# One core, hybrid of deformable convolution, attention and routed MLP: step tables per kind of image, image 0 raised without a DMA, q/k and routing projections on two row halves

**Profile.** One profiled execution on the slowest core, in us unless ns is written; L12 is line 12 of the kernel. 1 busy time (PEld: TensorE's weight loads), 2 busy tenths in 40 slices (PEclk: granted clock), 3 DMA queues, 4 the chain that ended last, 5 costly groups with the idle time before them and its releaser, 6 DMA issues. The chain is left out here.

```text
span 541.6 us, 13979 instructions
## 1 busy us (share of the span) xinstructions
PE 435.6 (80%) x5841; PEld 320.4 (59%) x5841; DVE 325.3 (60%) x478; ACT 298.0 (55%) x544; POOL 152.0 (28%) x121
## 2 busy tenths in 40 slices
PE   1316897799999999999999999998996678317485
PEld 0102674477777677777767767775774556317264
DVE  2215676677887788788778878868757423204034
ACT  1113563767777777777777777777664435012200
POOL 4130018006334612633451263405124020211000
PEclk9955698799999999999999999999999857755579
DMA  9359979966787787677878767875800000009307
GB/s 224 78 131 234 210 190 203 205 155 139 171 191 168 171 191 179 143 169 179 177 171 201 186 135 171 186 171 131 198 11 1 1 9 4 1 13 212 133 2 155
DMA packets 33645, 75.82 MB, mean 140 GB/s; under 512 B 22312, under 2 KB 25257, under 8 KB 27241
## 3 DMA queue, kind: packets, MB, share of 16 engines
q1 hardware_dynamic: 28698, 72.90, 58.5%
q10 hardware_dynamic: 4880, 1.98, 1.4%
HBM read 64.70 MB, written 7.01 MB: 132 GB/s over the span
## 5 line engine op out<-in xcount | busy, mean ns | idle before, releaser
L823 DVE TENSOR_TENSOR wring<-stage 96x640 f32<-96x640 f32 x192 | 158.4, 864 | 30.9 <-ACT stage L639 27.5
L995 PE MATMUL psum<-wring,zring 96*64 96x160 f32 (+4 forms) x1728 | 130.2, 295 | 7.3 <-DVE wring L823 7.3
L995 PEld LDWEIGHTS psum<-wring,zring 96*64 96x64 f32 x1728 | 106.0, 141 | 27.4 <-issue 24.0
L785 DVE TENSOR_REDUCE negmax<-psum 128x1 f32<-128x128 f32 (+3 forms) x64 | 48.5, 757 | 65.9 <-PE psum L848 65.8
L962 PE MATMUL psum<-kern,img 64*32 64x192 f32 x1536 | 59.6, 348 | 13.8 <-ACT zring L646 13.6
L646 ACT ACTIVATE zring<-psum 96x768 f32<-96x768 f32 x64 | 51.4, 802 | 26.4 <-PE psum L962 24.9
L672 ACT ACTIVATE pT<-psum 128x512 f32<-128x512 f32 (+2 forms) x96 | 46.5, 485 | 28.6 <-PE psum L856 27.6
L856 PE MATMUL psum<-const,prob 128*128 128x128 f32 x288 | 55.2, 306 | 7.9 <-ACT pT L672 5.5
L720 ACT ACTIVATE prob<-psum,negmax 128x128 f32<-128x128 f32 (+3 forms) x64 | 47.0, 734 | 16.5 <-DVE negmax L785 16.4
L843 PE MATMUL psum<-kT,qT 64*128 64x128 f32 (+4 forms) x400 | 51.9, 363 | 4.5 <-DVE kT L781 3.0
L636 ACT ACTIVATE stage<-stage,const 96x384 f32<-96x384 f32 x64 | 38.9, 608 | 25.4 <-DMA stage<-near 25.3
(11 more groups left out here) (116 smaller groups left out, 533.6 us busy)
## 6 DMA issues: line engine op xcount, KB each, us to landing
stage<-near SPq DMA_DIRECT2D x192, 288.0 KB, 5.7
w<-in_w SPq DMA_DIRECT2D x1, 2080.0 KB
tok<-in_x SPq DMA_DIRECT2D x8, 256.0 KB, 5.2
img<-img SPq DMA_DIRECT2D x8, 256.0 KB, 3.0
images<-img SPq DMA_DIRECT2D x8, 256.0 KB, 3.8
w<-in_w SPq DMA_DIRECT2D x1, 2048.0 KB
near<-tents SPq DMA_DIRECT2D x32, 45.0 KB
shifts<-offT SPq DMA_DIRECT2D x8, 128.0 KB, 5.9
```

What stands on the lines that cost most here:

```text
L785: dve.tensor_reduce(negmax[:, t:t + 1], score_rows(t, a), AX.XY, ALU.max, negate=True).then_inc(s["mx"], 1)
L823: dve.tensor_tensor(rows[:, ky, :, place], stage[0:KX, q % STG, ky, 1:, :], stage[0:KX, q % STG, ky, 0, :].unsqueeze(1).to_broadcast([KX, ...
L995: ins = pe.matmul(psum[C * e:C * e + C, 2 + half, (lo % 16) * W:(lo % 16 + n) * W], zring[0:KX, q % ZRING, i % 2 * 2 + e, ky * C:(ky + 1) ...
```

**Timings so far.**

| | us |
|---|---|
| median of 3 runs | 536.76 (536.1 to 539.37) |
| time of the profiled execution | 543.43 |
| its span, first to last instruction | 541.6 |
| busy PE, DVE, ACT, POOL | 435.6, 325.3, 298.0, 152.0 |
| DMA moved | 75.82 MB |
| mean granted PE clock | 0.882 of full |

**Reference program.**

```python
x = x + deform_conv(group_norm(x))       # x (8, 32, 32, 64): 8 images, 1024 pixels, 64 channels
t = to_tokens(x)                         # (8, 1024, 64)
t = t + causal_attention(ln(t))          # q,k,v = ln(t) @ W + b, one head of 64
y = ln(t)
logits = y @ gate_w.T + gate_b           # 32 experts
probs = softmax over the 1024 tokens; each expert takes its top 8 tokens per image
t = t + scatter(expert_mlp(pooled tokens) * probs)   # 65 -> 256 -> gelu -> 64
```

**Modification.**

- Every engine has four tables, one per kind of image: kind 0 for image 0, 1 for images 1 to 5, 2 for image 6, 3 for image 7. `in_order` sorts all steps of all images. Steps are finer (944 per image).
- Image 0: ACT and DVE write the shifted copy (`twin`) straight from PSUM, PE makes the group sums on both partition halves, and DVE normalises both copies itself (`normalise_first`), so that the raising DMA is gone for it. The statistics wait only for the unshifted copy. ACT makes two of the four small casts (`exact`) before its first other work.
- The tent stores have one semaphore per 64 rows of the image; the first of two loads that read such a pair waits for that pair alone.
- `channels` is 128 partitions x 512, stored by one ACT instruction. `project` is two matmuls of 64 rows, on partitions 0 to 63 and 64 to 127, and `gate` eight of 64 rows x 128 columns instead of four of 65 rows x 256. The biases are added where ACT and DVE take q, k and logits out of PSUM. The row of ones and its memset are gone.
- The order of the instructions changes. **At the start** PE does `mix` 0 to 2 of image 0 before it turns image 1, ACT does `rows` 0 of image 0 before its `tent`, DVE does the three `weights` steps of piece 0 before `raw` of image 1, and SP does `load` 3 and 4 of image 0 before `second_half` of image 1. `offsets` of image 1 stands after `pair` 3 of image 0 (before: ahead of `pair` 0). `norm` and `project` of image 0 stand together after `pair` 1 of image 1. **In the middle** the order is nearly kept. `project` of the next image stands ahead of `out`. **At the end** `max` 7 of image 6 stands before choice steps 1 and 2, `project` of image 7 before `value` 3 and `out` of image 6, and `score` 3 of image 7 before `norm2` and `gate` of image 6, which come after its `prob` 3 and 4.

```diff
+KIND_OF_IMAGE = [0, 1, 1, 1, 1, 1, 2, 3]
 # step 944 * image + at; of each table only some of the entries
-turn=[-140], offsets=[-117], mix=[-50, -47, -40, -30, 3, ...], pair=[-33, -32, -27, -25, 1, ...]
+kind 0: turn=[-4255], offsets=[-3263], mix=[-3103, -1967, -1279, 401, ...], pair=[161, 193, 209, 402, ...],
+        norm=[1457], project=[1473], score=[1553, 1633, ...]
+kind 1: turn=[-912], offsets=[-528], pair=[480, 496, 608, 624, ...], value=[..., 2528], out=[2560], project=[1600]
+kind 2: value=[2545, 2721, 3249, 3441], out=[3537], norm2=[4578], gate=[6337], prob=[..., 3393, 3395]
+kind 3: norm=[2450], project=[2481], score=[2609, 2641, 2689, 3169, 3251, 3297, 6353, 6737], prob=[..., 3633, 5073, 5681, ...]
...
     def second_half(self, sync, b):
         sync.wait_ge(self.s["pn"], b + 1)
-        sync.dma_start(self.img[C:P, b % 2, HALO - 1:HALO - 1 + H, :], self.rows(b)).then_inc(self.s_up[b % 2], 16)
+        if b > 0:
+            sync.dma_start(self.twin(b), self.rows(b)).then_inc(self.s_up[b % 2], 16)
...
-    def tents_kept(self, eng, b):
-        eng.wait_ge(self.s_near, 16 * 8 * (b + 1))
+    def tents_kept(self, eng, b, j):
+        eng.wait_ge(self.s_near[j], 16 * 2 * (b + 1))
...
+    def normalise_first(self, dve):
+        gs = self.gs
+        dve.wait_ge(self.s["raw_lo"], 1)
+        dve.wait_ge(self.s["raw_hi"], 1)
+        dve.wait_ge(self.s["rstd"], 1)
+        dve.tensor_scalar(self.rows(0), self.rows(0), gs[0:C, 0:1], gs[0:C, 4:5],
+                          ALU.subtract, ALU.mult).then_inc(self.s["pn"], 1)
+        dve.tensor_scalar(self.twin(0), self.twin(0), gs[C:P, 0:1], gs[C:P, 4:5],
+                          ALU.subtract, ALU.mult).then_inc(self.s["up0"], 1)
...
-            if p == 0:
-                prep.tents_kept(sync, b)
+            if p % 2 == 0:
+                prep.tents_kept(sync, b, p // 2)
...
         def keep_channels(act, done):
-            blocks = lnT[0:C, :].rearrange("c (q h p) -> c q h p", h=2, p=P)
-            for h in range(2):
-                ins = act.activation(blocks[:, :, h, :], psum[C * h:C * h + C, 4, :].rearrange("c (q p) -> c q p", p=P),
-                                     ACT.Copy)
-            ins.then_inc(done, 1)
+            act.activation(channels[:, :], psum[:, 4, :], ACT.Copy).then_inc(done, 1)
...
                 for h in range(2):
-                    ins = pe.matmul(psum[:, 4 + h, :], wqk[:, :], lnT[:, h * HB:(h + 1) * HB],
+                    ins = pe.matmul(psum[:, 4 + h, :], wqk[C * h:C * h + C, :], channels[C * h:C * h + C, :],
                                     start=True, stop=True)
...
                 for j in range(4):
-                    ins = pe.matmul(psum[E * j:E * j + E, 4, 0:T // 4], gate[:, :], lnT[:, j * (T // 4):(j + 1) * (T // 4)],
-                                    start=True, stop=True)
+                    for h in range(2):
+                        ins = pe.matmul(psum[E * j:E * j + E, 4 + h, 0:P], gate[C * h:C * h + C, :],
+                                        channels[C * h:C * h + C, j * P:(j + 1) * P], start=True, stop=True)
```

More of the change, by code:

```diff
@@ L39 @@
 REACH = 5
-STEPS, ROUND = 80, 242
-PE_AT = dict(
-    turn=[-140],
-    groups=[-133],
-    offsets=[-117],
-    mix=[-50, -47, -40, -30, 3, 7, 10, 15],
-    pair=[-33, -32, -27, -25, 1, 5, 6, 9, 13, 14, 18, 22, 23, 25, 28, 29],
-    back=[35],
-    norm=[52],
-    project=[84],
-    score=[88, 91, 96, 106, 112, 116, 121, 125],
-    prob=[92, 97, 111, 114, 117, 119, 122, 124, 126, 129, 131, 134],
-    value=[99, 118, 136, 160],
-    out=[162],
-    norm2=[181],
-    gate=[184])
-ACT_AT = dict(
-    raw=[-147],
-    leave=[-127],
-    tent=[-116, -114],
-    columns=[-63, -58, -50, -45, -37, 0, 5, 9],
-    rows=[-60, -55, -51, -38, 1, 3, 6, 10],
-    half=[15, 19],
-    norm=[40],
-    query=[82],
-    exp=[84, 88, 92, 98, 103, 107, 112, 117],
-    prob=[87, 91, 101, 104, 106, 108, 111, 114, 116, 118, 119, 121],
-    out=[125],
-    norm2=[174],
-    logits=[176])
@@ new lines @@
+SP_AT = (
+    dict(
+        second=[-6479],
+        tents=[-6463],
+        load=[-2767, -1743, 49, 145, 1921, 1953, 2017, 2018],
+        logits=[4849]),
+    dict(
+        second=[992],
+        tents=[1088],
+        load=[1888, 1904, 1920, 1952, 1968, 1984, 2000, 2016],
+        logits=[4880]),
+    dict(
+        second=[977],
+        tents=[1089],
+        load=[1921, 1922, 2001, 2033, 2865, 2866, 2867, 2868],
+        logits=[5697]),
+    dict(
+        second=[1058],
+        tents=[1937],
+        load=[2001, 2002, 2003, 2004, 2849, 2865, 2945, 2946],
+        logits=[11489]))
@@ L736, in dve_prepare @@
         def dve_prepare(dve, b, n):
-            if n in DVE_AT["raw"]:
+            at = table(DVE_AT, b)
+            if n in at["raw"]:
                 prep.keep_raw(dve, b, 1)
-            if n in DVE_AT["statistics"]:
+            if n in at["statistics"]:
                 prep.statistics(dve, b)
-            if n in DVE_AT["scales"]:
+                if b == 0:
+                    prep.keep_twin(dve, 1)
+            if n in at["scales"]:
                 prep.scales(dve, b)
```

613 lines of the change are left out of this document (422 added, 191 removed).

**Effect.** New time over old: 0.948, so faster.

The changed kernel takes **509.78 us** (median; 507.38 to 513.08) against 538.07 for the kernel before in the same comparison: a ratio of 0.948, 95% interval 0.941 to 0.955. A second comparison on another occasion gave 512.17 us and 0.943 (0.937 to 0.950). The forecast was 511, range 500 to 526. The profiled execution took 513.08 us with a span of 511.3; before it was 543.43 and 541.6, so the two traces lie 30.3 us of span apart. Some executions of either kernel fall into a slower state of the chip; the ratios leave out those over 1.5% above the kernel's fastest, so that they differ a little from the quotients of the medians.

The account below looks back on a forecast made before the run. PE's work was taken to bound the middle, DMAs the stretch after the first load, and waiting chains both ends. Terms of 6.2, 3, 3.9, 12 and 0.6 summed to 25.7 us, from 536.76 to 511, range 500 to 526.

Parts of the forecast that it names:

- Start: Up to the first load of tents: image 0's preparation gets shorter and the load leaves 6.2 us earlier (5.0 to 6.9).
- Entry: From first load to steady flow: the start's shift carries through, and image 0's later steps fill a PE hole, 3 us more.
- rival C: Entry and image 7's attention: tighter order brings the clock back, half-clock work shrinks by at most 9.5 us, 502; chance 0.20.
- Rival B: Start: image 1's late raising DMA eats 5.5 of 9.2 us, giving 517; chance 0.22 shared with Rival A.
- Middle: Six PE-bound steady steps: the projection takes 1.33 us, saving 0.65 each, 3.9 us together (0 to 5).
- rival D: Middle: project waits at the head of PE's list for channels in every image, up to 544 us; chance 0.06.
- End: Last two images' attention: earlier maximum 7, image 7 projection and score 3 win 12 us together (4 to 20).
- The term for score 3 ahead of norm and gate: End: image 7's score 3 no longer waits behind image 6's second norm and gate, 5 us.
- Rival A: End: a latency chain that a new order only shifts, 4 us instead of 12, 519; chance 0.22 shared with Rival B.
- Behind the end: Behind the last exponential only the last channels copy changes, 0.6 us.
- The sum: Whole kernel: 6.2 + 3 + 3.9 + 12 + 0.6 = 25.7 us, so 536.76 becomes 511; chance 0.45.
- Rival E: Start's gain lost in the DMA-bound stretch, 529 with Rival A, or 533 with no faster projection; chance 0.07.

Follow-up runs that it names:

- experiment 3: The changed kernel with image 0 raised by a DMA and normalised on POOL as before: 513.96 us, 0.950 of the kernel before.
- experiment 11: The changed kernel with the first loads of each image waiting for all eight offset stores, not the first two: 514.4 us in one execution.
- experiment 5: The changed kernel with the middle images' table for images 6 and 7 too, choice steps at their old places: 517.84 us, 0.957 of the kernel before.
- experiment 6: The changed kernel with scores 3 to 5 of image 7 behind image 6's gate, their maxima, exponentials and block 3's transposes moved likewise: 519.80 us, 0.962.
- experiment 7: The changed kernel with 11 dummy products of 128x256 on TensorE at the entry, 73 to 85 us: 513.12 us, 0.945 of the kernel before.
- experiment 12: The changed kernel with experiment 7's dummy products, image 1 prepared first, and one row step of image 0 behind the second tent step: 506.16 us, 0.935.
- experiment 1: The changed kernel with the old step tables for all images, so new mechanisms in the old order: 524.91 us, 0.971 of the kernel before.
- experiment 9: The changed kernel with old order tables and old projection, gate and channels copy, leaving only image 0's new start: 532.46 us, about 0.98.
- experiment 2: The changed kernel with the old 65-row projection, gate and channels copy, new order and start kept: 527.88 us, 0.974 of the kernel before.

**Why the prediction was right, step by step.**

**Start (6.2 predicted; 5.3 at the first load, 6.4 at image 0's tokens).** Right to the tenth up to the normalisation: it began at 11.76 (11.8 predicted) and ended at 13.42 (13.4). But two of its terms were off and cancelled: the statistics began 1.1 earlier, not 0.7 (7.00 for 8.10), and from there to the normalisation it took 4.76 for 4.10, 0.66 more and not 0.3. Then the offsets' second group took 2.73 where it had taken 1.47, and the tent stores began at 24.45 and not 23.2. That is one execution's pace: in the changed kernel's second trace the group took 2.21, the stores began at 23.35 and the first load left at 26.25, 6.4 earlier than before. `rows` 0 ahead of `tent` cost 0.54, taken at 0.7, and nothing in the second trace, where `mix` 0 took 0.87 and not 1.52. The four semaphores saved more than taken (distance 2.90, not 3.3). Of the gain, taking away the DMA and the POOL pass gives 4.5 at the start of the offsets (13.56 for experiment 3's 18.10) and 2.7 or 3.8 at the first load, beside the changed kernel's first or second trace; the semaphores give 1.65 (experiment 11).

The rule weighed against this part, that a semaphore's increment lands only after every earlier write of the same DMA engine (the Trainium skill, "DMA: Bandwidth & Descriptors", Queues, rings and completion order), would have left the distance near 4.46. With all eight waited for it is 4.54, with the first two alone 2.90. The load leaves 0.05 us behind the eighth store's issue, so the first two stores had landed by then. What the rule says of earlier writes is not refuted, since the stores ahead of them may have ended before; its price here was nought. What sets the 2.90 are the eight issues themselves.

**Entry (3 predicted, 2.5 came, 2.2 of it behind image 1).** Of the 2.5, 1.0 is the gain of one more steady step, which the prediction counted among the six of the middle; by its count 1.5 came. The size is right by luck. Image 1's preparation was late by more than predicted (normalised at 48.64, not 44.5): POOL's one-element power took 2.09 us and its pass 4.51, where the pass of the middle takes 3.79. The raising DMA, taken at 6, landed 3.1 after its issue, and that made good most of it. Loads of image 1 began at 66.56, predicted 65, before 71.21. Image 0's tokens to image 1's then took 46.85, as long as before (47.12), since the half clock now lay at 80 to 97; in experiments 5 and 6, with a good clock, it took 43.7. So rival C was alive: some 3 us are to be had at this place, and come in some executions. That activity releases the throttle (the Trainium skill, "TensorE: Matmul & The Clock Gate", Part 1) agrees with the trace of experiment 7, and no run here proves it. Rival B, image 1 eating the start, is seen on a smaller scale in the trace of experiment 12 (2.0 us). Experiment 3 shows the opposite once traces with a like clock are compared: its 3 us are still there at image 2's tokens. So by these traces B does not hold for the removed DMA.

**Middle (3.9 predicted, 5.2 from image 2 to image 7).** The mis-sized term: the projection was put at 1.33 and takes 0.96 from start to next start in a steady step, where it took 1.91; the gate fell from 0.64 to 0.45, put at nothing. That is 1.14 of the 1.37 by which PE's work fell (46.44 to 45.07); the rest is spread over its other instructions. PE's idle time rose by 0.33 to 0.76, waited for DVE's weights and not at the head of its list for `channels`: rival D did not come about. 1.37 - 0.33 = 1.04 is what the step gained. The prediction took the instruction's length as the gain in any order. Experiment 1 shows that this is so only with the new tables: in the old order half of it (0.51) went into the wait for k. That two row tiles work side by side is a rule of the Trainium skill ("TensorEngine Tiling (Array Packing)", Key Properties); the trace agrees with it in full, 0.96 for the 1.0 it would give.

**End (12 predicted, 12.9 came).** Maximum 7 of image 6 came at once behind its score (2 us), image 7's first score 17.2 us behind its tokens instead of 25.6, and the last exponential 18.5 behind that first score instead of 23.0. The term for score 3 ahead of norm and gate, 5, is shown at 6.5 by experiment 6. The rest, projection and maximum together, was put at 7 and measures 6.4: in experiment 6 the first score is as early as in the changed kernel (8.4 us won), but the wait behind the gate then grows by 2.0 (25.0 us from first score to last exponential, 23.0 before). Without the end tables the step is 44.4 long (experiment 5), with the old order throughout 47.3 (experiment 1). So the tables of the two last images are worth 8.7 of the 12.9; 4.2 come without them, 1.3 with the old order throughout and the rest with the middle table, which also has the projection ahead of `out`. The prediction gave all 12 to the order at the end. Rival C came about here in part: the half-clock time between image 7's tokens and its last exponential fell from 20.6 to 10.3 us, and that is inside the 12.9. The order brings it about: the three traces in the old order (before, experiments 1 and 9) have 20.6 and the others 10.3 to 13.8, all but experiment 6's with 20.5. No run has the one without the other, so what of the 12.9 is the clock's stays open. Rival A, a chain that no order shortens, is refuted by all three.

**Behind the end (0.6 predicted, 3.3 came).** The logits follow the last exponential after 19.74 us instead of 21.73. The copy of `channels` fell from 1.19 to 0.60 and the gate behind it from 1.08 to 0.68, which gives 1.0. The other 1.0 is the order's: experiment 2, with the old copy and gate, has 20.71. The rest, 1.3, lies in the fixed part and is no gain that can be told: it took 62.58 us before, 61.24 in the changed kernel's first trace and 59.85 in its second.

**The sum** was 25.7 and came out 30.3 between the two profiled executions, 28.3 between the medians. Rival E, a start that is lost in the DMA-bound stretch, did not come about: by experiment 3 its 3 us are kept, and by the trace of experiment 9 the whole start is kept in the old order: 8.1 at image 0's tokens (4.5 by experiment 1's trace), and 4.5 more at image 1's, where the clock of that execution was 1.00 at 100 to 110 and not 0.52. Still open: why experiment 2 lost 14 to 17 us by the ratios, where its six steps (6.4), its end (1.9) and its last copy and gate (1.0) explain 9.

**What to carry to other kernels.**

Where the middle is bound by one engine at 98 to 99%, its own instructions are worth up to their length once per image: 1.04 of 1.37 us here, and 0.5 of 1.0 in an order where the engine then waited for the next copy. Otherwise the order matters at the ends, where nothing lies beside the chain. There, look for an instruction whose inputs are ready and whose place in its engine's list is behind one that waits: moving three such scores gave 6.5 us in the traces, with PE's clock at half for 10 us less. The removed DMA, the first image's own table and an earlier preparation of image 1 each gave nothing that the times can show; for the DMA, traces with a like clock show 3 us. So a gain at the start is judged when the second image is through, and between traces whose clock was alike there: two executions of one kernel can differ by more than the gain.

**What the runs showed that had not been expected.**

- POOL's `pow` on 64x1 took 0.22 to 2.09 us in one execution (up to 4.30 in the second), and its pass over 64x1024 took 4.51 instead of 3.79, beside DVE's multiplications of 96x640. Those rose from 864 to 940 ns in the mean. The ones beside none of POOL's layer norms, sums and passes take 811 ns in both traces. Those that overlap such POOL work for over half their length take 1.10 us (80 of 192; before 0.96, 56 of 192). Experiment 1 with its old order has 861 in the mean, so it is the new order that lays more of them beside POOL.
- The clock's half-level stretches lie partly elsewhere from one execution of the same kernel to the next: at 80 to 97 in one, at 21 to 49, 52 to 55, 79 to 86 and 96 to 107 in another, 17 and 48 us in all, for 1 us at the last exponential. Both have one that begins near 80.
- The parts of the change are not additive: a steady step fell by 0.5 us with the new projection in the old order (46.87 to 46.37) and by 1.04 in the new one; in the old order PE waited 0.51 us for k.
